# MetaFormer block: the image loop written out, and the router's lines turned once an image

## The diff under test

The loop is replaced by written-out periods. The router's weight of chunk k stands in column k of a 32-column block (a window of a 63-column tile of zeros), so that all eight chunks add up in one bank, line k of each block of 32 for chunk k. The bank is copied once an image, after chunk 7, and one matmul in `LF` turns all 32 lines with a wider `pick`. Many places in `AT` move by half a step to a few steps.

```diff
 AT = {
-    ("RL", "SP"): (-8.5, -2.5, 5.5, 13.5),
+    ("RL", "SP"): (-11, -5, 3, 11),
...
-    ("FS", "POOL"): (14.5, 24, 28.5, 31),
+    ("FS", "POOL"): (16, 25, 30.5, 33.5),
...
-    ("LF", "PE"): (-34.5,),
+    ("LF", "PE"): (-34,),
...
-    ("RANK2", "DVE"): (-18.5, -18),
+    ("RANK2", "DVE"): (-19.5, -18.5),
-    ("DO", "SP"): (-19, -17.5, -16, -14.5, -13, -11.5, -10, -8.5),
-    ("SC", "POOL"): (-17, -17, -17, -17, -17, -16.5, -9, -9),
+    ("DO", "SP"): (-17.5, -16, -14.5, -13, -11.5, -10, -8.5, -7),
+    ("SC", "POOL"): (-16, -16, -16, -16, -16, -15.5, -8, -8),
...
-        rw_c = sb("rw_c", [P, HALVES, 32], F32)
-        pick = sb("pick", [P, 4], F32)
+        rw_c = sb("rw_c", [P, HALVES, 2 * 32 - 1], F32)
+        pick = sb("pick", [P, BLOCKS], F32)
...
-            peeled = (N_FULL - 1) % TURN + 1
-            for b in range(FIRST_FULL, FIRST_FULL + peeled):
+            for b in range(FIRST_FULL, FIRST_FULL + N_FULL):
                 period(Period(b, b % TURN, FULL, tail, used))
                 used += len(full.uses)
-            b0 = FIRST_FULL + peeled
-            with eng.Fori(0, (N_FULL - peeled) // TURN) as i:
-                for k in range(TURN):
-                    b = nc.snap(i * TURN + (b0 + k), engines=[eng.engine], min_val=b0 + k,
-                                max_val=FIRST_FULL + N_FULL - 1)
-                    period(Period(b, (b0 + k) % TURN, FULL, tail, used + k * len(full.uses)))
...
-            def flatten(b, k):
-
-                pe.wait_ge(s_flat, CHUNKS * b + k + 1)
-                col = LOGIT_COL + 4 * k
-                return nc.tensor.matmul(gate_ps[:, col:col + 4], lines[:], pick[:], start=True, stop=True)
...
-                    if k:
-                        flatten(b, k - 1)
...
-                            m = nc.tensor.matmul(gate_ps[32 * j:32 * (j + 1), LINE_COL:LINE_COL + P], rw_c[:, h, :],
-                                                 X[:, h, tokens(4 * (k % X_RING) + j, P)], start=(h == 0),
-                                                 stop=(h == HALVES - 1), tile_position=(0, 32 * j),
+                            m = nc.tensor.matmul(gate_ps[32 * j:32 * (j + 1), LINE_COL:LINE_COL + P],
+                                                 rw_c[:, h, 31 - k:63 - k],
+                                                 X[:, h, tokens(4 * (k % X_RING) + j, P)], start=(k + h == 0),
+                                                 stop=(k == CHUNKS - 1 and h == HALVES - 1), tile_position=(0, 32 * j),
                                                  skip_group_check=True)
...
                 elif kind == "LF":
-                    flatten(b, CHUNKS - 1).then_inc(s_line, 1)
+
+                    pe.wait_ge(s_flat, b + 1)
+                    nc.tensor.matmul(gate_ps[:, LOGIT_COL:LOGIT_COL + BLOCKS], lines[:], pick[:],
+                                     start=True, stop=True).then_inc(s_line, 1)
...
-                    act.wait_ge(s_logit, CHUNKS * b + k + 1)
-                    nc.scalar.copy(lines[:], gate_ps[:, LINE_COL:LINE_COL + P]).then_inc(s_flat, 1)
+                    if k == CHUNKS - 1:
+                        act.wait_ge(s_logit, CHUNKS * (b + 1))
+                        nc.scalar.copy(lines[:], gate_ps[:, LINE_COL:LINE_COL + P]).then_inc(s_flat, 1)
```

More of the change, by code:

```diff
@@ L30 @@
 AT = {
[16 rows of a table removed]
[16 rows of a table added]
     ("N2M", "DVE"): (-34.5, -34.5, -33, -32.5),
     ("TK", "DVE"): (-32, -30, -28, -27, -27, -25, -24, -21),
[1 row of a table removed]
[1 row of a table added]
     ("RANK1", "DVE"): (-20,),
     ("RANK1", "PE"): (-19.5,),
[1 row of a table removed]
[1 row of a table added]
     ("ZS", "DVE"): (-31.5, -30.5, -29.5, -28),
[5 rows of a table removed]
[5 rows of a table added]
     ("N1M", "DVE"): (-75.5, -72),
-    ("NORM", "ACT"): (-72, -71, -68, -67, -66, -64.5, -61, -60),
-    ("SE1", "DVE"): (-58,),
+    ("NORM", "ACT"): (-72, -71, -68, -67.5, -66.5, -65, -61, -60.5),
+    ("SE1", "DVE"): (-57.5,),
     ("SE1", "PE"): (-56.5,),
@@ L67 @@
     ("SE3", "ACT"): (-55.5,),
-    ("SE4", "DVE"): (-54.5,),
+    ("SE4", "DVE"): (-55.5,),
     ("XC", "PE"): (-70, -69.5, -66.5, -65, -64.5, -63, -59, -58),
-    ("XC", "ACT"): (-71, -69, -67, -65.5, -65, -63.5, -59.5, -59),
+    ("XC", "ACT"): (-71, -69, -67, -65.5, -65.5, -63.5, -59.5, -59),
 }
@@ L361, in _ @@
             for dst, width in ((ident[:], P), (tri_f, P), (digits[:].rearrange("p k d -> p (k d)"), 4 * DIGITS),
-                               (group_mask[:], KGROUPS), (spare[:], EXTRA), (out_row[:], BLOCKS), (pick[:], 4)):
+                               (group_mask[:], KGROUPS), (spare[:], EXTRA), (out_row[:], BLOCKS), (pick[:], BLOCKS)):
                 sp.dma_start(dst, consts[:, n:n + width]).then_inc(s_const, DMA)
@@ L741, in prepare @@
                 dve.wait_ge(s_const, DMA * 15)
-                nc.vector.memset(rw_c[:, :, 1:32], 0.0)
-                nc.vector.tensor_copy(rw_c[:, :, 0], rw[:])
+                nc.vector.memset(rw_c[:, :, 0:31], 0.0)
+                nc.vector.memset(rw_c[:, :, 32:63], 0.0)
+                nc.vector.tensor_copy(rw_c[:, :, 31], rw[:])
                 nc.vector.tensor_copy(tri[:], tri_f).then_inc(s_wsplit, 1)
@@ L1011 @@
         np.kron(np.eye(groups), np.ones((relu_h, 1))), last_row,
-        np.arange(n_tokens).reshape(P, blocks), np.kron(np.eye(4), np.eye(P // 4)[:, 0:1])], axis=1).astype(np.float32)
+        np.arange(n_tokens).reshape(P, blocks), np.kron(np.eye(4), np.eye(P // 4)[:, 0:blocks // 4]).reshape(P, 4, -1).swapaxes(1, 2).reshape(P, -1)], axis=1).astype(np.float32)
     xc = np.asarray(x).reshape(images, channels, n_tokens)
```

## The computation

```python
x = x + conv_ref(_ln_c(x), ...)      # per-image squeeze and excitation gives a, b; max over 2 of x*a+b
t = _to_tokens(x)                    # (32, 4096, 256)
# L0_ffn_ref, on the layer-normed tokens:
weights = (jnp.einsum('bsd,do->bso', x, wr) + br)[..., 0]   # the router: one logit a token
k = max(1, int(0.5 * s)); kk = k - 1
_, idx = jax.lax.top_k(weights, k)
sel = take_along_axis(x, idx[:, :kk])                       # 2047 tokens an image
h = gelu(einsum('bkd,dh->bkh', sel, w1) + b1)               # 256 -> 1024
y = (einsum('bkh,hd->bkd', h, w2) + b2) * w_sel[..., None]  # 1024 -> 256
processed = jnp.zeros_like(x).at[batch_idx, sel_idx].set(y)
return processed + x                                        # then t + this, back to images
```

## Where the time went without the edit

| | before |
|---|---|
| time, median of 3 runs (lowest to highest) | 4097.9 us (4097.3 to 4102.24) |
| the profiled execution: its time, its span | 4094.91 us, 4092.8 us |
| mean granted TensorE clock, as a share of full speed | 0.977 |
| TensorE (PE) busy | 3880.7 us, 95% |
| ScalarE (ACT) busy | 3476.9 us, 85% |
| VectorE (DVE) busy | 3391.2 us, 83% |
| GpSimd (POOL) busy | 1600.1 us, 39% |
| the chain that ended last | PE 71%, ACT 13%, DVE 7%, issue 6% |
| packets on the two instruction queues | 216 with 3.54 MB, 279 with 2.29 MB |
| `flatten` on PE (line 502) | 512 instructions, 74.1 us busy, 215 ns mean |
| router matmuls on PE (line 545) | 4096 instructions, 169.6 us busy |

### Its profile

The page is one execution under the profiler, slowest core; times in us unless marked ns, Lnnn a source line. Parts: engine busy times, 40 slices in busy tenths (PEclk is TensorE's granted clock), DMA queues, the critical chain, the costliest instruction groups (busy, mean ns, idle before and its releaser), DMA issues.

```text
span 4092.8 us, 83796 instructions
## 1 busy us (share of the span) xinstructions
PE 3880.7 (95%) x23620; PEld 3172.4 (78%) x23620; DVE 3391.2 (83%) x9195; ACT 3476.9 (85%) x6978; POOL 1600.1 (39%) x1541
## 2 busy tenths in 40 slices
PE   3499999999999999999999999999999999999998
PEld 2378888778878887887888788778878887888877
DVE  6788888888878888887889788888878888888743
ACT  4689989888989888998888889878989888989765
POOL 0333344443334443334443244433334443344441
PEclk8699999999999999999999999999999999999999
DMA  5445445535445445445445445535445445444330
GB/s 163 129 164 164 154 142 185 163 129 179 143 137 182 156 143 170 146 141 179 154 142 179 135 144 184 161 131 180 142 138 181 156 143 163 152 140 160 126 99 31
DMA packets 436235, 614.81 MB, mean 150 GB/s; under 512 B 42688, under 2 KB 314754, under 8 KB 435740
## 3 DMA queue, kind: packets, MB, share of 16 engines
q1 hardware_dynamic: 362012, 473.43, 36.2%
q0 software_dynamic: 73728, 135.56, 9.2%
HBM read 339.15 MB, written 337.64 MB: 165 GB/s over the span
## 4 chain that ended last, share of the span: by engine, by line
PE 71%; ACT 13%; DVE 7%; issue 6%; POOL 1%; DMA 1%; SPq 0%; DVEq 0%; ACTq 0%; POOLq 0%
PE psum L602 28%; PE psum L590 28%; PE psum L476 12%; ACT T L641 4%; PE psum L545 2%; ACT branch L665 2%; ACT g L710 2%; ACT g_hi L716 1%; ACT T L649 1%; POOL x_table L443 1%; DVE g_lo L963 1%; DVE X L863 1%; DVE stats L818 1%; ACT T L632 1%; DVE stats L811 1%
## 5 line engine op out<-in xcount | busy, mean ns | idle before, releaser
L443 POOL DMA_INDIRECT x_table<-T,index x1024 | 1082.4, 1057 | 550.6 <-issue 547.7
L455 POOL DMA_INDIRECT out<-rows x512 | 516.5, 1009 | 1938.7 <-DVE rows L946 1625.2
L963 DVE TENSOR_TENSOR g_lo<-g,g_hi 128x512 fp32r<-128x512 f32 x1024 | 695.7, 687 | 292.9 <-ACT g_hi L716 252.9
L710 ACT ACTIVATE g<-psum,fb 128x512 f32<-128x512 f32 x1024 | 715.0, 698 | 226.7 <-DVE g_lo L963 127.8
L590 PE MATMUL psum<-xs_hi,w_hi 128*128 128x512 f32 x2048 | 858.2, 419 | 26.6 <-issue 24.7
L602 PE MATMUL psum<-g_hi,w_hi 128*128 128x512 f32 x2048 | 849.0, 415 | 25.5 <-issue 19.3
L590 PE MATMUL psum<-xs_lo,w_hi 128*128 128x512 f32 x2048 | 808.7, 395 | 0.0
L590 PE MATMUL psum<-xs_hi,w_lo 128*128 128x512 f32 x2048 | 806.6, 394 | 0.0
L602 PE MATMUL psum<-g_hi,w_lo 128*128 128x512 f32 x2048 | 805.9, 393 | 0.0
L602 PE MATMUL psum<-g_lo,w_hi 128*128 128x512 f32 x2048 | 802.6, 392 | 0.0
L716 ACT CAST g_hi<-g 128x512 fp32r<-128x512 f32 x1024 | 644.2, 629 | 14.3
(11 more groups left out here) (113 smaller groups left out, 5714.8 us busy)
## 6 DMA issues: line engine op xcount, KB each, us to landing
T<-x_tokens SPq DMA_DIRECT2D x256, 512.0 KB, 6.5
X<-x SPq DMA_DIRECT2D x256, 512.0 KB, 4.9
out<-T SPq DMA_DIRECT2D x256, 512.0 KB, 5.4
rows<-x_table SPq DMA_DIRECT2D x128, 520.0 KB, 4.2
x_table<-T,index POOLq DMA_INDIRECT x1024
out<-rows POOLq DMA_INDIRECT x512, 2.5
T<-ffn_w SPq DMA_DIRECT2D x2, 1024.0 KB, 6.9
cw<-conv_w SPq DMA_DIRECT2D x2, 128.0 KB, 4.2
```

The source lines that it names most:

```text
L443: pool.indirect_dma_start(x_table[q], IndirectOffsetOnAxis(ap=index[:, j:j + 1], axis=0), T[q][:, j, :], None, bounds_check=CHOSEN - 1, oo ...
L455: pool.indirect_dma_start(out, IndirectOffsetOnAxis(ap=row_id, axis=0), rows[k][:, i, 0:C], None, bounds_check=ROWS - 1, oob_is_err=False) ...
L710: nc.scalar.activation(fresh[:], h_ps[s % 2][:], ACT.Gelu_apprx_tanh, bias=fb1[:, h:h + 1]).then_inc(s_g, 1)
L963: nc.vector.tensor_tensor(g_lo[place(q, s, LO_RING)][:], g[place(q, s, G_RING)][:], g_hi[s % HI_RING][:].bitcast(F32), ALU.subtract).then_ ...
```

## On the chip

Faster: a run takes 2.4% less time than it did.

The changed kernel takes 4001.46 us (median of 4 runs, 4000.07 to 4001.57) against 4099.73 us (4 runs, 4097.3 to 4102.24): a ratio of 0.9759, 95% interval 0.9743 to 0.9776. That is 98 us less, inside the range of the prediction and 6.5 us from its figure. The sum came out nearly right, but its terms did not; the experiments show that the errors cancelled.

The account below looks back on a forecast made before the run. It took TensorE, busy 95% of the span, as the bound: 4097.9 less 93 us (49 small matmul, 44 loop) is 4005 us, plus a few kept for returning stops: 4008 us, 8 times in 10 between 3975 and 4045 us.

Parts of the forecast that it names:

- The bound: Whole kernel: TensorE is busy 95% of the span, so what leaves its stream should leave the time nearly whole.
- The loop's term: Loop turns: TensorE stops 8 times before first products, 6 before second, taken for jumps; 24.7 + 19.3 = 44 us saved.
- the loop registers' arithmetic: On the engines in the loop: its removal was counted as slack, off the path while TensorE leads; no gain.
- The small matmul's term: Line-turning matmul before the router's: runs 32 times instead of 256; 224 times 0.22 us is 49 us saved.
- The copies: ScalarE: 224 copies fewer, counted as slack off the path while TensorE leads; no gain.
- The new places: Table of jobs: moved places matter only where a job lands ahead of its operand; no term in the sum.
- The prediction's way to a slower kernel: One moved job makes TensorE wait some 5 us in each of 28 full periods: 140 us lost, about 4145 us.
- stops that come back: Stops reappearing in other places after the change: a few microseconds kept for them, from 4005 to 4008 us.

## Afterwards

### Why the prediction was right in its sum, and wrong in its terms

**Main cause.** The time fell from 4099.7 to 4001.5 us mainly because the loop is written out: with that edit alone the kernel took 4008.7 us against 4095.6 us, 86.9 us less. Each of the eight jumps back cost about 9.5 us (periods of 129.2 us with a jump, 119.7 us without), 76 us together; the other periods became 0.4 us shorter, some 11 us. At each jump TensorE's branch lasted 3.3 to 3.9 us, against 0.08 us the one time that the loop was left, and an instruction packet landed in each of the sixteen stops that TensorE made behind the jumps.

**The bound was read rightly, but less reached the time than the prediction said.** It said that TensorE bounds the kernel, so that what leaves its stream leaves the time nearly whole. For the loop's stops this held. Seven small matmuls an image put back into the changed kernel, without their copies, added 27 us to the stream, and the kernel became 15 to 16 us slower (4016.5 us against 4001.5 and 4000.8 us); the rest was given back between its transposes, which then waited less.

**The loop's term was mis-sized: 44 us forecast, 87 measured.** Three things were missing. First, the sum took only the stops put down to no cause, 8 in front of the first products and 6 in front of the second. These were the jumps, as the prediction supposed, and all of them went. There were two at every turn, 16: the other two were the wait of 6.1 us put down to VectorE, which the prediction quoted as proof that TensorE waits for hardly anything else. VectorE had stopped at the same turn, and the profile named it as the last to come. Together the sixteen are 50 us. Second, the stop has a price after its end: in the 5 us stretch in which the first stop of a turn ended the granted clock was 0.66, and the products behind each stop started 0.42 us apart instead of 0.23, 14 a turn, 2.7 us a turn, about 22 us in all. This hid in the busy time, where a list of waits does not show it; it shows when some 740 matmul instructions are timed over a stretch with a turn (129 us, 122.9 us of them busy) and over one without (120 us, 119.5 us busy). The Trainium skill (TensorE: Matmul & The Clock Gate, section "Part 1: The HAM clock gate") gives 426.7 ns from start to start for such a matmul at the lower clock; the trace agrees, with 0.42 to 0.43 us. Third, the loop registers' arithmetic was counted as slack; 0.4 us a period, some 11 us, went with the loop, and that arithmetic is the likely, untested, reason. The three add up to 83 us; the 4 us that are left have no row.

**The small matmul's term was mis-sized: 49 us forecast, 18 to 25 measured.** Gathering the router's lines in one bank, with one copy and one small matmul an image, took 18.2 us off with the old places in the table of jobs and 24.6 us with the new ones, both with the loop written out. The prediction read 0.22 us from the small matmul's start to the next one's start. That is not what its removal saves, because the matmul in front of it and the one behind it do not close up wholly: from the start of the last transpose to that of the router's first matmul it is 0.32 us with the small matmul and still 0.20 us without. Counted from the first of the eight transposes, without the small one the router's first matmul comes after 0.96 us, and with it after 1.09 us. The difference, 0.12 to 0.13 us, is the price in the stream, 224 times, 27 to 29 us; and where TensorE is then earlier it waits a little more in other places (6.6 us for VectorE's `rows` in the changed kernel, 0.5 us with the matmuls put back, and about as much again in what is too short for the list of waits).

**The copies were slack for the most part, as forecast.** With seven matmuls an image back but not the 224 copies of 0.29 us, the kernel took 4016.5 us; with matmuls and copies, in the order of before, 4025.4 us, both with the loop written out and the new places. So some 9 of 65 us of ScalarE's copies, or their waits, reached the time. No run put the copies back alone.

**The new places were forecast to matter only where a job lands ahead of its operand. One did, by little.** The whole change with the old places took 3990.5 us against 4000.8 us with the new ones. With the new places TensorE waits twice an image for VectorE, 28 times 0.2 us each, and a period is 119.2 instead of 118.7 us. These two waits are part of the price: other waits became shorter, so that the listed waits grew by 5 us, and TensorE's busy time grew by another 5.5 us, for which no run shows the reason. The prediction's way to a slower kernel was a moved job that costs 5 us an image; it happened at a tenth of that. For stops that come back it had kept 3 us (4005 to 4008 us).

**The errors cancelled, by luck.** The gain of the loop was forecast 43 us too low, that of the small matmuls 24 to 31 us too high, and the loss by the new places some 10 us too low. The terms as measured, one after the other, are -87 (loop), -18 (gathering), +10 (places): -95 us, where the whole change took off 97 and 98 us in its two measurements. Forecast were -44, -49 and 0: -93 us.

**A trap on the way.** The gathering alone, with the loop and the old places kept, took 50.0 us off, just the 49 us that the prediction gave the small matmul. But there the eight turns had only one stop each (27.3 us in 8) and cost 6.0 instead of 9.5 us, some 28 us of the 50. A single run with one part of the change would have confirmed a wrong price.

### What to carry to other kernels

The price of an instruction in a full stream is the distance between its neighbours with it, less their distance without it, and not its own start-to-start time. Even that price reaches the time only as far as the engine does not wait longer elsewhere: of 27 us in the stream, 15 to 16 us reached it when the small matmuls were put back. The price of a stop is read by comparing the same work over a whole period with and without it, since the clock behind the stop costs as well as the stop. When two terms of a sum are both uncertain, a total that comes out right proves neither: undo each part alone, and look at the waits of each run, because parts can change each other's price.

### What the runs showed of the hardware that was not expected

A turn of a hardware loop with a long body (three images, 368 us from jump to jump) cost about 9.5 us: two stops of TensorE of some 3 us, in each of which an instruction packet of 16 KB lands, and the lower clock for about 14 products of 128x512 afterwards, which start 0.42 us apart instead of 0.23 us. The branch of TensorE's queue itself lasted 3.3 to 3.9 us where it jumped, and 0.08 us where it did not. With the body changed a little the same loop had one stop a turn and cost 6.0 us, so this price depends on the code, in a way that is left open. In written-out code of over 70,000 instructions, with 4.6 to 4.7 MB of them moved on the two instruction queues, no such stop showed between 350 and 3700 us.
